# First layer of a conv-attention hybrid: q and k in one 128-column map, and maps and mix as fp32r triples

## The chip, the cores and the metric

One core of a Trainium2 chip runs the whole program in one launch. The time is the device time of that core in microseconds, as the median of several runs.

## The reference

The program is a chain of a convolutional attention layer, a two-way row recurrence, two attention layers with dense and expert layers behind them. Only the first layer is touched by the change:

```python
def _L0_conv_ref(x, w1, b1, w2, b2, w3, b3, alpha):
    n, c, h, w = x.shape                       # 4, 512, 16, 16
    xf = x.reshape(n, c, h * w)
    q = jnp.einsum('oc,bcp->bpo', w1, xf) + b1             # 64 channels
    k = jnp.einsum('oc,bcp->bop', w2, xf) + b2[:, None]    # 64 channels
    v = jnp.einsum('oc,bcp->bop', w3, xf) + b3[:, None]    # 512 channels
    attn = jax.nn.softmax(jnp.einsum('bpo,boq->bpq', q, k), axis=-1)
    out = jnp.einsum('bcj,bij->bci', v, attn)
    return (alpha[0] * out).reshape(n, c, h, w) + x
```

Four images of 256 pixels make 1024 tokens. The second layer, the row scan, then goes through the 16 rows of the image one after the other, down and up again.

## The kernel before

**The first layer.** x lies in `XT` as four chunks of 128 channels by 1024 tokens (`XTK[:, k, :]`), loaded by four DMAs. Each engine has its own instruction list, which it works through in order; semaphores (`l0_...` for this layer) tie the lists together.

TensorE (from line 617) first makes q and k: for each of the four chunks k, for w1 and w2 and for two halves of the tokens, one plain fp32 matmul of a 128x64 weight block against 128x512 of x, into the PSUM banks 0 to 3 (16 products). Then come eight tiles of v, 128 tokens by 512 channels each, four fp32 products to a tile, into the banks 4 to 7 in turn (line 639, recorded at the helper's line 610). After the second tile the scores are put in: eight products of q against k, into the banks 0 to 3. From the fifth tile on, a tile waits until the one four before it has left its bank (`l0_v_out`). Then TensorE flips the 16 blocks of the softmax (line 647, recorded at line 614) into the banks 4 to 7, and computes the mix: for four channel blocks and four images two products of 128x256 each (line 653), 32 in all. A plain fp32 matmul shows as two records in the trace. The row scan (line 668) follows on TensorE.

ScalarE (line 1018 on) adds the biases while it evicts q and k (line 1022), takes the eight exponentials with their sums (line 1026) once the negated maximum is there, and evicts the flipped blocks (line 1031). VectorE evicts the v tiles into `R` (line 1298), in between takes the maximum (line 1302) and scales the softmax by alpha over its sum (lines 1306 to 1308); behind the mix it adds the result to x (lines 1315 and 1319), which lets the row scan begin.

SyncE issues all loads in the order of lines 362 to 375: w1, w2, x, w3, constants, biases, then the weights of the second and third layer, among them `base_d` (line 375), which is used by the dense layer behind the second attention.

**Buffers.** `XT` and `WAB` share their memory with `XE` and `WE`, the fp32r views in which later layers keep the high and low parts of their operands; `WC` shares with `WCR`, `SC` with `SCR`. base_d is loaded into the last third of `WAB`.

**Triples.** Later layers already compute their products from parts: a ScalarE copy rounds an operand to fp32r (the high part), VectorE subtracts that from the operand (the low part), and `parted` (line 685) makes three matmuls of the two pairs: high by high, high by low, low by high.

Of the kernel before, what the change touches and what calls it, by code (L numbers as in the profile page):

```python
# [25 lines left out]
F32 = mybir.dt.float32  # L26
# [4 lines left out]
ALU = mybir.AluOpType  # L31
ACT = mybir.ActivationFunctionType
AX = mybir.AxisListType.X

P = 128
D = 512
KC = D // P
B, HH, WW = 4, 16, 16
PIX = HH * WW
T = B * PIX  # L40
NT = T // P
CR = 64
# [21 lines left out]
SMALL = {}  # L64
# [49 lines left out]
def build(nc, a):  # L114
    ctx = ExitStack()
    with ctx:
        def sb(name, shape, dt=F32):
            return ctx.enter_context(nc.sbuf_tensor(name, shape, dt))

        def sem(name):  # L120
            return ctx.enter_context(nc.semaphore(name))


        HALF = 12288
        with ExitStack() as place:
            WC = place.enter_context(nc.sbuf_tensor("WC", [P, 8192], F32))
        WCR = sb("WCR", [P, 8192], F32R)
        R = sb("R", [P, NT, D])
# [3 lines left out]
        SCR = sb("SCR", [P, 5120], F32R)  # L132
# [8 lines left out]
        token = sb("token", [P, max(NT2, NT3)], I32)  # L141
        ab3, ab3lb, neg_lb = (sb(n, [P, KC]) for n in ("ab3", "ab3lb", "neg_lb"))
        gidx = sb("gidx", [P, 4], I32)
        stat = sb("stat", [P, 6])
        mv = sb("mv", [P, 2, 2])
        rstd, rstd2 = sb("rstd", [P, 2]), sb("rstd2", [P, 2])
# [9 lines left out]
        with ExitStack() as place:  # L156
            XT = place.enter_context(nc.sbuf_tensor("XT", [P, KC * T], F32))
            WAB = place.enter_context(nc.sbuf_tensor("WAB", [P, 2 * HALF], F32))
# [3 lines left out]
        with ExitStack() as place:  # L162
            XE, WE = (place.enter_context(nc.sbuf_tensor(n, [P, w], F32R)) for n, w in (("XE", KC * T), ("WE", 2 * HALF)))
        PS = ctx.enter_context(nc.psum_tensor("PS", [P, 8, 512], F32))
# [5 lines left out]
        def small(name, j=0, n=1):  # L170
            return SMA[:, SMALL[name][0] + j:SMALL[name][0] + j + n]

        def chunks(ap, k=KC):
            return ap.rearrange("p (k n) -> p k n", k=k)


        w1_0, w2_0 = chunks(WC[:, 0:KC * CR]), chunks(WC[:, KC * CR:2 * KC * CR])
        w3_0 = chunks(WC[:, 512:512 + KC * D])
        wc_1 = chunks(WC[:, 2560:2560 + KC * D])
        XTK = chunks(XT[:, :])  # L180
        XT5 = XT[:, :].rearrange("p (k b h w) -> p k b h w", k=KC, b=B, h=HH)
        FB5 = H[:, :].rearrange("p (k b h w) -> p k b h w", k=KC, b=B, h=HH)
        q_0, k_0 = H[0:CR, 0:T], H[0:CR, T:2 * T]
        p_0 = chunks(H[:, 2 * T:4 * T], NT)
        pt_0 = WAB[:, 8192:8192 + 2 * T].rearrange("p (b j i) -> p b j i", b=B, j=2)

        xnt = [chunks(XE[:, 1024 * m:1024 * m + 1024]) for m in range(2)]
        kT = [chunks(XT[:, 2048 + 1024 * u:3072 + 1024 * u]) for u in range(2)]
# [19 lines left out]
        xh, xl = chunks(XH[:, :]), chunks(XL[:, :])  # L208
# [56 lines left out]
        ld_x = [sem(f"ld_x{k}") for k in range(KC)]  # L265
        ld_qk, ld_const, ld_l0, ld_l1, ld_a2, ld_base = (sem(n) for n in ("ld_qk", "ld_const", "ld_l0", "ld_l1", "ld_a2", "ld_base"))
        ld_a3, ld_rows3, ld_f, ld_s = (sem(n) for n in ("ld_a3", "ld_rows3", "ld_f", "ld_s"))
        made = sem("made")
        dve_own, pool_own, tick = sem("dve_own"), sem("pool_own"), sem("tick")
        l0_qk, l0_qk_out, l0_v, l0_v_out, l0_s, l0_nm, l0_e, l0_p, l0_t, l0_t_out, l0_o = (sem("l0_" + n) for n in (  # L270
            "qk", "qk_out", "v", "v_out", "s", "nm", "e", "p", "t", "t_out", "o"))
        row_in, row_mm, row_fb = sem("row_in"), sem("row_mm"), sem("row_fb")
# [2 lines left out]
        def sems(prefix, names):  # L275
# [16 lines left out]
                    v=lambda m, k: wqkv_p[m][:, k, 2 * D:3 * D], o=lambda m, k: wo_p[m][:, k, :], qb="qb2", kb="kb2"),  # L292
# [66 lines left out]

        @block.sync  # L360
        def _(sp):
            sp.dma_start(w1_0, a["w1"].rearrange("(k p) n -> p k n", p=P)).then_inc(ld_qk, 16)
            sp.dma_start(w2_0, a["w2"].rearrange("(k p) n -> p k n", p=P)).then_inc(ld_qk, 16)
            for k in range(KC):
                sp.dma_start(XTK[:, k, :].rearrange("p (b q) -> p b q", b=B),
                             a["x"].rearrange("b (k p) q -> k p b q", p=P)[k]).then_inc(ld_x[k], 16)
            sp.dma_start(w3_0, a["w3"].rearrange("(k p) n -> p k n", p=P)).then_inc(ld_l0, 16)
            sp.dma_start(CST[:, :], a["const"]).then_inc(ld_const, 16)
            sp.dma_start(SMA[:, :], a["small"]).then_inc(ld_const, 16)
            sp.dma_start(wc_1, a["wc"].rearrange("(k p) n -> p k n", p=P)).then_inc(ld_l1, 16)  # L370
            sp.dma_start(wqkv_2, a["wqkv2"].rearrange("(k p) n -> p k n", p=P)).then_inc(ld_a2, 16)
            sp.dma_start(wo_2, a["wo2"].rearrange("(k p) n -> p k n", p=P)).then_inc(ld_a2, 16)
            sp.dma_start(VB[:, :], a["vb2"].partition_broadcast(P)).then_inc(ld_a2, 16)
            sp.dma_start(OB[:, :], a["ob2"].partition_broadcast(P)).then_inc(ld_a2, 16)
            sp.dma_start(base_d, a["base_d"].rearrange("(k p) n -> p k n", p=P)).then_inc(ld_base, 16)
            def store_rows(l):

# [57 lines left out]
            last = table(sp, ordi, NT2 - 1, E2 - 1)  # L435
# [170 lines left out]
        def _(pe):  # L606
            def product(out, pairs):

                for n, (lhsT, rhs) in enumerate(pairs):
                    last = nc.tensor.matmul(out, lhsT, rhs, start=n == 0, stop=n == len(pairs) - 1)  # L610
                return last
# [2 lines left out]
                return nc.tensor.transpose(out, src, ident if ident_ is None else ident_)  # L614


            pe.wait_ge(ld_qk, 32)
            for k in range(KC):
                pe.wait_ge(ld_x[k], 16)
                for m, w in enumerate((w1_0, w2_0)):  # L620
                    for n in range(2):
                        last = nc.tensor.matmul(PS[0:CR, 2 * m + n, :], w[:, k, :], XTK[:, k, 512 * n:512 * n + 512],  # L622
                                                start=k == 0, stop=k == KC - 1)
                        if k == KC - 1:
                            last.then_inc(l0_qk, 1)
            pe.wait_ge(ld_l0, 16)
            for n in range(NT):
                if n == 2:

                    pe.wait_ge(l0_qk_out, 4)  # L630
                    for i in range(NT):
                        b = i // 2
                        last = product(PS[:, b, PIX * (i % 2):PIX * (i % 2) + PIX],
                                       [(q_0[:, P * i:P * i + P], k_0[:, PIX * b:PIX * b + PIX])])
                    last.then_inc(l0_s, 1)
                if n >= 4:
                    pe.wait_ge(l0_v_out, n - 3)
                product(PS[:, 4 + n % 4, :],
                        [(XTK[:, k, P * n:P * n + P], w3_0[:, k, :]) for k in range(KC)]).then_inc(l0_v, 1)

            pe.wait_ge(ld_const, 32)
            pe.wait_ge(l0_p, 1)
            pe.wait_ge(l0_v_out, NT)
            for b in range(B):
# [5 lines left out]
            pe.wait_ge(l0_t_out, B)  # L650
            for c in range(KC):
                for b in range(B):
                    last = product(PS[:, 2 * c + b // 2, PIX * (b % 2):PIX * (b % 2) + PIX],
                                   [(R[:, 2 * b + j, P * c:P * c + P], pt_0[:, b, j, :]) for j in range(2)])
                last.then_inc(l0_o, 1)


# [22 lines left out]
            for i in range(NT):  # L680
                for k in range(KC):
                    last = flip(PS[:, i, P * k:P * k + P], XTK[:, k, P * i:P * i + P])
                last.then_inc(tok_t, 1)

            def parted(high, low):

                return [(high[0], high[1]), (high[0], low[1]), (low[0], high[1])]

            def attention(l):
                s, A = att, ATT[l]  # L690
# [324 lines left out]
        @block.scalar  # L1015
        def _(act):

            act.wait_ge(ld_const, 32)
            for m, (dst, bias) in enumerate(((q_0, "b1"), (k_0, "b2"))):
                for n in range(2):  # L1020
                    act.wait_ge(l0_qk, 2 * m + n + 1)
                    nc.scalar.activation(dst[:, 512 * n:512 * n + 512], PS[0:CR, 2 * m + n, :], ACT.Identity,
                                         bias=small(bias)[0:CR, :]).then_inc(l0_qk_out, 1)
            act.wait_ge(l0_nm, 1)
            for i in range(NT):
                last = nc.scalar.activation(p_0[:, i, :], PS[:, i // 2, PIX * (i % 2):PIX * (i % 2) + PIX], ACT.Exp,
                                            bias=nm[:, i:i + 1], accum_out=sums[:, i:i + 1])
            last.then_inc(l0_e, 1)
            for b in range(B):
                act.wait_ge(l0_t, b + 1)  # L1030
                nc.scalar.activation(pt_0[:, b, :, :].rearrange("p j i -> p (j i)"), PS[:, 4 + b, :], ACT.Copy).then_inc(l0_t_out, 1)

            with act.Fori(0, HH - 1) as i:
                for k in range(KC):
# [249 lines left out]
        def _(dve):  # L1284
            own = Chain(dve, dve_own, tick)
            v = nc.vector
            dve.wait_ge(ld_const, 32)
            dve.wait_ge(made, 2)
            v.tensor_copy(identb[:, :], ident).then_inc(made, 1)
            v.tensor_copy(causalb[:, :], causal).then_inc(made, 1)  # L1290
# [1 line left out]
            own(v.tensor_scalar(ab3[:, :], small("b3", 0, KC), small("alpha"), None, ALU.mult))  # L1292
            own(v.tensor_tensor(ab3lb[:, :], ab3[:, :], small("lb", 0, KC), ALU.add))
            own(v.tensor_scalar(neg_lb[:, :], small("lb", 0, KC), -1.0, None, ALU.mult))
            def values_out(first, to):
                for i in range(first, to):
                    dve.wait_ge(l0_v, i + 1)
                    v.tensor_copy(R[:, i, :], PS[:, 4 + i % 4, :]).then_inc(l0_v_out, 1)

            values_out(0, 2)  # L1300
            dve.wait_ge(l0_s, 1)
            own(v.reduce_max(mx[:, 0:NT], PS[:, 0:4, :].rearrange("p b (t n) -> p (b t) n", t=2), AX))
            v.tensor_scalar(nm[:, 0:NT], mx[:, 0:NT], -1.0, None, ALU.mult).then_inc(l0_nm, 1)
            values_out(2, 5)
            dve.wait_ge(l0_e, 1)
            own(v.reciprocal(rinv[:, 0:NT], sums[:, 0:NT]))
            own(v.tensor_scalar(rinv[:, 0:NT], rinv[:, 0:NT], small("alpha"), None, ALU.mult))
            v.tensor_tensor(p_0, p_0, rinv[:, 0:NT].unsqueeze(2).to_broadcast([P, NT, PIX]), ALU.mult).then_inc(l0_p, 1)
            values_out(5, NT)
            for c in range(KC):  # L1310

                dve.wait_ge(l0_o, c + 1)
# [540 lines left out]
```

## Time and profile before

| | |
|---|---|
| runs | 1956.66, 1958.44, 1958.95 us; median 1958.44 |
| profiled execution | 1957.29 us, its span 1955.5 us |
| mean granted TensorE clock | 0.951 |
| busy: TensorE, weight loads | 1769.0 us (90%), 1465.5 us (75%) |
| busy: VectorE, ScalarE, GpSimd | 993.3 us (51%), 755.2 us (39%), 350.0 us (18%) |

The span runs from the first to the last instruction of the profiled execution; its time is a little longer, as what lies around the span is counted as well. Matmuls are pipelined, so a busy TensorE isn't one at its peak. The granted clock is the share of full speed that the chip's throttle let TensorE have.

### The profile page before, as it was taken

The numbers are of one execution on the slowest core, as the hardware profiler recorded it, in microseconds if no ns is written. First come the engines' busy times: TensorE is split into PE (matmuls) and PEld (weight loads), VectorE is DVE, ScalarE is ACT, GpSimd is POOL, SyncE is SP. The second block draws the span as 40 slices with busy tenths as digits, with TensorE's granted clock in tenths as the row PEclk, the third lists the DMA queues.
The fourth block names the chain that finished last, engine by engine and source line by source line (L and its number), as shares of the span: only waits on it lengthen the run. The fifth ranks groups of instructions, "written<-read, shape, count | busy, mean of one in ns | idle before, by whom it ended". The sixth has DMA issues, their size and how long they took to land.

```text
span 1955.5 us, 32499 instructions
## 1 busy us (share of the span) xinstructions
PE 1769.0 (90%) x9980; PEld 1465.5 (75%) x9981; DVE 993.3 (51%) x1841; ACT 755.2 (39%) x1587; POOL 350.0 (18%) x418
## 2 busy tenths in 40 slices
PE   8998899979989999999589996899899898999982
PEld 3898777758768888888467774688688787898871
DVE  2233555565644435454465556434463635455665
ACT  1230355543233324343345454444343234344451
POOL 0030100000221212232221104000000342344430
PEclk9999899989999999999789996899999999999995
DMA  6000000120033344445600020000400015445566
GB/s 239 0 0 0 1 1 1 66 76 1 1 118 142 150 161 160 161 150 198 226 7 1 1 108 22 1 1 1 189 32 1 0 21 171 161 165 192 198 211 226
DMA packets 75416, 174.14 MB, mean 89 GB/s; under 512 B 16288, under 2 KB 22592, under 8 KB 69696
## 3 DMA queue, kind: packets, MB, share of 16 engines
q1 hardware_dynamic: 64064, 141.45, 20.1%
q0 software_dynamic: 11264, 31.53, 4.7%
q8 instruction: 54, 0.88, 0.2%
q14 instruction: 34, 0.28, 0.1%
HBM read 150.87 MB, written 22.08 MB: 88 GB/s over the span
## 4 chain that ended last, share of the span: by engine, by line
PE 77%; DVE 12%; ACT 4%; DMA 3%; issue 2%; POOL 1%; DVEq 0%; SPq 0%; ACTq 0%; POOLq 0%
PE PS L610 25%; PE PS L948 18%; PE PS L968 9%; PE PS L910 9%; PE PS L614 6%; PE PS L668 6%; PE PS L736 2%; PE PS L766 2%; DVE R L1369 2%; ACT SC L1081 2%; DVE mx L1429 1%; DVE SC L1440 1%; DVE SC L1517 1%; PE PS L622 1%; DVE XL L1524 1%
## 5 line engine op out<-in xcount | busy, mean ns | idle before, releaser
L948 PE MATMUL PS<-WE,XE 128*128 128x512 f32 (+1 forms) x1944 | 398.5, 363 | 8.6 <-DVE WE L1712 7.3
L948 PEld LDWEIGHTS PS<-WE,XE 128*128 128x128 f32 x1944 | 341.0, 190 | 50.2 <-issue 9.0
L610 PE MATMUL PS<-XH,GU 128*128 128x512 f32 x864 | 280.2, 393 | 14.1 <-DVE XL L1524 9.6
L614 PE MATMUL PS<-CST,SC 128*128 128x128 f32 (+2 forms) x1149 | 179.1, 292 | 76.5 <-DVE SC L1404 26.7
L614 PEld LDWEIGHTS PS<-CST,SC 128*128 128x128 f32 (+2 forms) x1149 | 141.2, 149 | 114.5 <-issue 39.3
L968 PE MATMUL PS<-WE,XE 128*128 128x512 f32 (+1 forms) x855 | 215.2, 403 | 11.8 <-DVE WE L1712 6.7
L1712 DVE TENSOR_TENSOR WE<-WC,WE 128x704 fp32r<-128x704 f32 (+2 forms) x144 | 191.4, 1369 | 64.6 <-ACT WE L1203 42.0
L910 PE MATMUL PS<-DN,HID 128*128 128x512 f32 x840 | 202.3, 390 | 3.4 <-DVE HID L1696 3.2
L610 PEld LDWEIGHTS PS<-XH,GU 128*128 128x128 f32 x864 | 163.8, 190 | 50.0 <-DVE XL L1524 9.9
L968 PEld LDWEIGHTS PS<-WE,XE 128*128 128x128 f32 (+1 forms) x855 | 158.6, 191 | 45.5 <-DVE WE L1712 7.5
L910 PEld LDWEIGHTS PS<-DN,HID 128*128 128x128 f32 x840 | 157.3, 188 | 37.5 <-DVE HID L1696 5.0
L610 PE MATMUL PS<-XL,GU 128*128 128x512 f32 x432 | 169.4, 392 | 0.0
L1081 ACT ACTIVATE SC<-PS,nm 128x256 f32<-128x256 f32 (+1 forms) x256 | 111.0, 446 | 106.2 <-DVE nm L1430 106.2
L1219 ACT ACTIVATE SC<-PS 128x512 f32<-128x512 f32 (+1 forms) x81 | 40.9, 531 | 221.2 <-PE PS L948 219.7
L1203 ACT ACTIVATE WE<-WC 128x704 fp32r<-128x704 f32 (+1 forms) x96 | 106.7, 1160 | 41.2 <-PE PS L948 21.4
L1733 DVE TENSOR_TENSOR SC<-PS,SC 128x512 f32<-128x512 f32 (+1 forms) x81 | 47.4, 607 | 148.2 <-ACT SC L1219 146.8
L668 PE MATMUL PS<-XT,WC 128*128 x960 | 111.2, 276 | 2.1 <-DVE XT L1336 0.4
L668 PEld LDWEIGHTS PS<-XT,WC 128*128 128x128 f32 x960 | 109.6, 192 | 3.9 <-issue 3.6
L610 PE MATMUL PS<-XE,WE 128*128 128x256 f32 x640 | 100.0, 292 | 7.5 <-DVE XE L1409 5.8
L1696 DVE TENSOR_TENSOR HID<-SC,HID 128x512 fp32r<-128x512 f32 x70 | 48.5, 692 | 105.8 <-ACT HID L1190 105.7
L610 PEld LDWEIGHTS PS<-XE,WE 128*128 128x128 f32 x640 | 88.7, 196 | 16.7 <-DVE XE L1409 7.8
L538 POOL DMA_INDIRECT slot_dst<-choice,H x48 | 53.4, 1112 | 245.7 <-DVE H L1617 231.6
(213 smaller groups left out, 2353.2 us busy)
## 6 DMA issues: line engine op xcount, KB each, us to landing
WC<-in_e_gu SPq DMA_DIRECT2D x16, 2048.0 KB, 8.4
WC<-in_e_gu SPq DMA_DIRECT2D x32, 704.0 KB, 4.2
WC<-in_e_d SPq DMA_DIRECT2D x16, 1024.0 KB, 7.2
WC<-in_e_d SPq DMA_DIRECT2D x16, 512.0 KB, 4.0
WAB<-ytok SPq DMA_DIRECT2D x8, 1024.0 KB, 12.3
WAB<-in_s_w SPq DMA_DIRECT2D x1, 5632.0 KB, 15.9
WAB<-in_base_gu SPq DMA_DIRECT2D x4, 1024.0 KB, 6.1
xrows<-SC SPq DMA_DIRECT2D x16, 256.0 KB, 2.5
```

The costliest lines, as they stand in the source:

```text
L538: nc.gpsimd.indirect_dma_start(out=slot_dst[l], out_offset=bass.IndirectOffsetOnAxis(ap=posi[:, t, j:j + 1], axis=0), in_=choice[:, j, t:t ...
L610: last = nc.tensor.matmul(out, lhsT, rhs, start=n == 0, stop=n == len(pairs) - 1)
L614: return nc.tensor.transpose(out, src, ident if ident_ is None else ident_)
L668: mm = nc.tensor.matmul(PS[:, o, 0:B * WW], wc_1[:, k, P * o:P * o + P], XT5[:, k, :, bass.ds(h, 1), :], start=k == 0, stop=k == KC - 1, s ...
L910: last = nc.tensor.matmul(PS[:, 4 + i, :], lhsT, rhs, start=f == 0 and n == 0, stop=f == nf - 1 and n == 2)
L948: last = nc.tensor.matmul(PS[:, 2 * blk + part, 0:bw], lhsT, rhs, start=k == 0 and m == 0, stop=k == KC - 1 and m == 2)
L968: last = nc.tensor.matmul(PS[:, 7, :], lhsT, rhs, start=m == 0 and p == 0, stop=m == 1 and p == len(pairs) - 1)
L1081: last = nc.scalar.activation(PR[:, n % 2, h, 0:w], two_banks(n)[:, h, 0:w], ACT.Exp, bias=nm[:, c:c + 1], scale=SCALE, accum_out=sums[:, ...
L1203: nc.scalar.activation(e_gu[l][0][:, 2 * h + k, :], e_in[l][h][:, k, :], ACT.Copy).then_inc(s[f"hi{h}"], 1)
L1696: v.tensor_tensor(hid_l[c % 2], hid[:, c % 2, :], hid_h[c % 2].bitcast(F32), ALU.subtract).then_inc(s["hl"], 1)
L1712: v.tensor_tensor(dst, full, high.bitcast(F32), ALU.subtract).then_inc(s[name], 1)
L1733: v.tensor_tensor(h_e[:, blk, 0:bw], PS[:, 2 * blk + 1, 0:bw], sg_e[:, blk, 0:bw], ALU.mult).then_inc(s["hh"], 1)
```

## The change

Each operand of the first layer's maps and of its mix is split into a high and a low part, and each fp32 product becomes three fp32r matmuls. w1 and w2 stand side by side as one 128-column weight block, so that q comes out on partitions 0 to 63 and k on 64 to 127 of one PSUM bank. The bias of k is therefore loaded once more, onto partitions 64 to 127. v leaves PSUM in two steps, a ScalarE copy (high part) and a VectorE subtraction (low part), and so do the flipped blocks of the softmax. The scores stay plain fp32. The parts lie in `WE`, `WCR` and `SCR`; one of them takes the place of base_d, whose load now waits for the end of the mix. `parted` moves up and is unchanged.

```diff
-        w1_0, w2_0 = chunks(WC[:, 0:KC * CR]), chunks(WC[:, KC * CR:2 * KC * CR])
-        w3_0 = chunks(WC[:, 512:512 + KC * D])
+        w12_0, w3_0 = WC[:, 0:512], WC[:, 512:512 + KC * D]
+        w12_p = [WE[:, 8192:8704], WCR[:, 0:512]]
+        w3_p = [WE[:, 8704:10752], WCR[:, 512:2560]]
+        x_p = [WE[:, HALF + 4096 * m:HALF + 4096 * m + 4096] for m in range(2)]
+        v_p = [chunks(SCR[:, 0:4096], NT), chunks(WE[:, HALF + 8192:HALF + 12288], NT)]
...
-        pt_0 = WAB[:, 8192:8192 + 2 * T].rearrange("p (b j i) -> p b j i", b=B, j=2)
+        pt_p = [part.rearrange("p (b j i) -> p b j i", b=B, j=2) for part in (WCR[:, 4608:6656], WE[:, 8192:10240])]
...
         @block.sync
...
+            b2 = SMALL["b2"][0]
+            sp.dma_start(b2_high[CR:2 * CR, :], a["small"][0:CR, b2:b2 + 1], allow_slow_non_contiguous=True).then_inc(ld_const, 16)
...
+            sp.wait_ge(l0_o, KC)
             sp.dma_start(base_d, a["base_d"].rearrange("(k p) n -> p k n", p=P)).then_inc(ld_base, 16)
...
         @block.tensor
...
+            w12, w3, x = ([chunks(part) for part in parts] for parts in (w12_p, w3_p, x_p))
             for k in range(KC):
-                pe.wait_ge(ld_x[k], 16)
-                for m, w in enumerate((w1_0, w2_0)):
-                    for n in range(2):
-                        last = nc.tensor.matmul(PS[0:CR, 2 * m + n, :], w[:, k, :], XTK[:, k, 512 * n:512 * n + 512],
-                                                start=k == 0, stop=k == KC - 1)
-                        if k == KC - 1:
-                            last.then_inc(l0_qk, 1)
-            pe.wait_ge(ld_l0, 16)
+                pe.wait_ge(l0_xl, k + 1)
+                if k == 0:
+                    pe.wait_ge(l0_wl, 1)
+                for n in range(2):
+                    at = slice(512 * n, 512 * n + 512)
+                    for m, (lhsT, rhs) in enumerate(parted((w12[0][:, k, :], x[0][:, k, at]), (w12[1][:, k, :], x[1][:, k, at]))):
+                        last = nc.tensor.matmul(PS[:, n, :], lhsT, rhs, start=k == 0 and m == 0, stop=k == KC - 1 and m == 2)
+                    if k == KC - 1:
+                        last.then_inc(l0_qk, 1)
...
-                product(PS[:, 4 + n % 4, :],
-                        [(XTK[:, k, P * n:P * n + P], w3_0[:, k, :]) for k in range(KC)]).then_inc(l0_v, 1)
-
-            pe.wait_ge(ld_const, 32)
+                tok = slice(P * n, P * n + P)
+                for k in range(KC):
+                    if n == 0:
+                        pe.wait_ge(l0_wl, k + 2)
+                    for m, (lhsT, rhs) in enumerate(parted((x[0][:, k, tok], w3[0][:, k, :]), (x[1][:, k, tok], w3[1][:, k, :]))):
+                        last = nc.tensor.matmul(PS[:, 4 + n % 4, :], lhsT, rhs, start=k == 0 and m == 0, stop=k == KC - 1 and m == 2)
+                last.then_inc(l0_v, 1)
+
+            pe.wait_ge(ld_const, 48)
...
-                    last = product(PS[:, 2 * c + b // 2, PIX * (b % 2):PIX * (b % 2) + PIX],
-                                   [(R[:, 2 * b + j, P * c:P * c + P], pt_0[:, b, j, :]) for j in range(2)])
+                    last = product(PS[:, 2 * c + b // 2, PIX * (b % 2):PIX * (b % 2) + PIX], [one for j in range(2) for one in parted(
+                        *((v_p[m][:, 2 * b + j, P * c:P * c + P], pt_p[m][:, b, j, :]) for m in range(2)))])
...
         @block.scalar
         def _(act):
...
+            act.wait_ge(ld_qk, 32)
+            nc.scalar.activation(w12_p[0], w12_0, ACT.Copy).then_inc(l0_wh, 1)
+            for k in range(KC):
+                at = slice(T * k, T * k + T)
+                act.wait_ge(ld_x[k], 16)
+                nc.scalar.activation(x_p[0][:, at], XT[:, at], ACT.Copy).then_inc(l0_xh, 1)
+            act.wait_ge(ld_l0, 16)
+            for k in range(KC):
+                at = slice(D * k, D * k + D)
+                nc.scalar.activation(w3_p[0][:, at], w3_0[:, at], ACT.Copy).then_inc(l0_wh, 1)
+            act.wait_ge(ld_const, 48)
+            for n in range(2):
+                act.wait_ge(l0_qk, n + 1)
+                nc.scalar.activation(q_0[:, 512 * n:512 * n + 512], PS[0:CR, n, :], ACT.Identity, bias=small("b1")[0:CR, :]).then_inc(l0_qk_out, 1)
+                nc.scalar.activation(k_0[:, 512 * n:512 * n + 512], PS[CR:2 * CR, n, :], ACT.Identity,
+                                     bias=b2_high[CR:2 * CR, :]).then_inc(l0_qk_out, 1)
+
+            def values_high(first, to):
+                for i in range(first, to):
+                    act.wait_ge(l0_v, i + 1)
+                    nc.scalar.activation(v_p[0][:, i, :], PS[:, 4 + i % 4, :], ACT.Copy).then_inc(l0_vh, 1)
+
+            values_high(0, 3)
             act.wait_ge(l0_nm, 1)
...
             last.then_inc(l0_e, 1)
+            values_high(3, NT)
             for b in range(B):
                 act.wait_ge(l0_t, b + 1)
-                nc.scalar.activation(pt_0[:, b, :, :].rearrange("p j i -> p (j i)"), PS[:, 4 + b, :], ACT.Copy).then_inc(l0_t_out, 1)
+                nc.scalar.activation(pt_p[0][:, b, :, :].rearrange("p j i -> p (j i)"), PS[:, 4 + b, :], ACT.Copy).then_inc(l0_th, 1)
...
         @block.vector
...
+            def less(dst, full, high):
+                return v.tensor_tensor(dst, full, high.bitcast(F32), ALU.subtract)
+
+            dve.wait_ge(l0_wh, 1)
+            less(w12_p[1], w12_0, w12_p[0]).then_inc(l0_wl, 1)
+            for k in range(KC):
+                at = slice(T * k, T * k + T)
+                dve.wait_ge(l0_xh, k + 1)
+                less(x_p[1][:, at], XT[:, at], x_p[0][:, at]).then_inc(l0_xl, 1)
+            for k in range(KC):
+                at = slice(D * k, D * k + D)
+                dve.wait_ge(l0_wh, k + 2)
+                less(w3_p[1][:, at], w3_0[:, at], w3_p[0][:, at]).then_inc(l0_wl, 1)
...
-            def values_out(first, to):
+            def values_low(first, to):
                 for i in range(first, to):
-                    dve.wait_ge(l0_v, i + 1)
-                    v.tensor_copy(R[:, i, :], PS[:, 4 + i % 4, :]).then_inc(l0_v_out, 1)
-
-            values_out(0, 2)
+                    dve.wait_ge(l0_vh, i + 1)
+                    less(v_p[1][:, i, :], PS[:, 4 + i % 4, :], v_p[0][:, i, :]).then_inc(l0_v_out, 1)
+
+            values_low(0, 2)
             dve.wait_ge(l0_s, 1)
...
-            values_out(2, 5)
+            values_low(2, 3)
             dve.wait_ge(l0_e, 1)
...
-            values_out(5, NT)
+            values_low(3, NT)
+            for b in range(B):
+                dve.wait_ge(l0_th, b + 1)
+                less(pt_p[1][:, b, :, :].rearrange("p j i -> p (j i)"), PS[:, 4 + b, :],
+                     pt_p[0][:, b, :, :].rearrange("p j i -> p (j i)")).then_inc(l0_t_out, 1)
```

## Rows read from the trace of the kernel before

**Rows 1.** The page: chain that ended last, shares of the span.

```profile
PE 77%; DVE 12%; ACT 4%; DMA 3%; issue 2%; POOL 1%; DVEq 0%; SPq 0%; ACTq 0%; POOLq 0%
```

**Rows 2.** The chain from 0 to 23.5: start, duration, what.

```profile
1.76 4.67 DMA XT<-in_x
6.56 16.87 PE PS L622 x32
```

**Rows 3.** The chain from 22 to 75.

```profile
23.43 31.52 PE PS L610 x80
...
55.81 0.65 PE PS L614 x4
...
58.60 14.08 PE PS L610 x64
```

**Rows 4.** Windows of TensorE, the scores: us, busy (records), granted clock, DMA share, GB/s.

```profile
30.30:34.07 3.77, 3.77 (x17) 1.00 0.55 212
```

**Rows 5.** fp32r matmuls of later layers: two pieces of the chain, one timeline row.

```profile
445.63 2.72 PE PS L910 x12
236.70 3.06 PE PS L610 x24
200.14 13.30 PE L610 MATMUL PS<-XE,WE 128*128 128x256 f32 x96 [1.41 <-DVE XE L1409]
```

**Rows 6.** Single lines: shortest/median/longest ns, first and last start, shape.

```profile
L1041 ACT ACTIVATE WE<-WAB x8: 1040/1042/1042, 124.7 to 131.3; 128x1024 fp32r<-128x1024 f32 x8
L1388 DVE TENSOR_TENSOR WCR<-WC,WE x8: 1215/1218/1226, 956.1 to 985.1; 128x1024 fp32r<-128x1024 f32 x8
L1064 ACT ACTIVATE XE<-PS x8: 597/597/598, 196.4 to 334.7; 128x512 fp32r<-128x512 f32 x8
L1409 DVE TENSOR_TENSOR XE<-PS,XE x8: 678/684/692, 197.5 to 335.4; 128x512 fp32r<-128x512 f32 x8
```

**Rows 7.** Loads: issue and landing of x and w3, constants there, 4-byte load.

```profile
L365 SPq DMA_DIRECT2D XT<-in_x x4: 499/507/508, 1.8 to 3.4; - x4
DMA to landing us min/median/max: 4.7/5.9/7.1
L367 SPq DMA_DIRECT2D WC<-in_w x1: 1275/1275/1275, 3.9 to 3.9; - x1
DMA to landing us min/median/max: 9.6/9.6/9.6
14.52 0.23 DVE L1289 CAST identb<-CST 128x128 bf16<-128x128 f32 x1 [14.40 <-DMA SMA<-in_small]
H<-slot_dst SPq DMA_DIRECT2D x1, 11.5 KB, 3.9
```

**Rows 8.** Timeline of ScalarE and VectorE in the first layer.

```profile
20.94 1.28 ACT L1022 ACT_TABLE_LOAD   x1 [20.81 <-PE PS L622]
36.71 0.47 ACT L1026 ACTIVATE H<-PS,nm 128x256 f32<-128x256 f32 x1 [12.07 <-DVE nm L1303]
40.23 0.24 ACT L1026 ACTIVATION_READ_ACCUMULATOR H<-PS,nm 128x1 f32 x1
45.29 0.19 DVE L1306 RECIPROCAL rinv<-sums 128x8 f32<-128x8 f32 x1
45.78 2.29 DVE L1308 TENSOR_TENSOR H<-H,rinv 128x2048 f32<-128x2048 f32 x1
56.48 2.06 ACT L1031 ACTIVATE WAB<-PS 128x512 f32<-128x512 f32 x4 [16.01 <-PE PS L614]
```

**Rows 9.** Windows of TensorE: the mix, and the second attention's start; columns as above.

```profile
58.60:72.68 14.08, 14.08 (x66) 1.00 0.00 0
196.00:197.00 1.00, 0.33 (x4) 0.91 0.00 0
200.14:203.20 3.06, 3.06 (x14) 0.50 0.00 0
```

**Rows 10.** Longest waits in SyncE's queue: us, times, longest.

```profile
SPq L426 <- PE PS L610: 357.2, 1, 357.2
```

More of the change, by code:

```diff
@@ L143, in build @@
         gidx = sb("gidx", [P, 4], I32)
+        b2_high = sb("b2_high", [P, 1])
         stat = sb("stat", [P, 6])
@@ L269, in build @@
         dve_own, pool_own, tick = sem("dve_own"), sem("pool_own"), sem("tick")
+        l0_xh, l0_xl, l0_wh, l0_wl, l0_vh, l0_th = (sem("l0_" + n) for n in ("xh", "xl", "wh", "wl", "vh", "th"))
         l0_qk, l0_qk_out, l0_v, l0_v_out, l0_s, l0_nm, l0_e, l0_p, l0_t, l0_t_out, l0_o = (sem("l0_" + n) for n in (
@@ L361, in _ @@
         def _(sp):
-            sp.dma_start(w1_0, a["w1"].rearrange("(k p) n -> p k n", p=P)).then_inc(ld_qk, 16)
-            sp.dma_start(w2_0, a["w2"].rearrange("(k p) n -> p k n", p=P)).then_inc(ld_qk, 16)
+            for m, w in enumerate(("w1", "w2")):
+                sp.dma_start(chunks(w12_0)[:, :, CR * m:CR * m + CR], a[w].rearrange("(k p) n -> p k n", p=P)).then_inc(ld_qk, 16)
             for k in range(KC):
@@ L366, in _ @@
                              a["x"].rearrange("b (k p) q -> k p b q", p=P)[k]).then_inc(ld_x[k], 16)
-            sp.dma_start(w3_0, a["w3"].rearrange("(k p) n -> p k n", p=P)).then_inc(ld_l0, 16)
+            sp.dma_start(chunks(w3_0), a["w3"].rearrange("(k p) n -> p k n", p=P)).then_inc(ld_l0, 16)
             sp.dma_start(CST[:, :], a["const"]).then_inc(ld_const, 16)
             sp.dma_start(SMA[:, :], a["small"]).then_inc(ld_const, 16)
+            b2 = SMALL["b2"][0]
+            sp.dma_start(b2_high[CR:2 * CR, :], a["small"][0:CR, b2:b2 + 1], allow_slow_non_contiguous=True).then_inc(ld_const, 16)
             sp.dma_start(wc_1, a["wc"].rearrange("(k p) n -> p k n", p=P)).then_inc(ld_l1, 16)
@@ L614, in flip, with parted @@
                 return nc.tensor.transpose(out, src, ident if ident_ is None else ident_)
-            pe.wait_ge(ld_qk, 32)
+            def parted(high, low):
+                return [(high[0], high[1]), (high[0], low[1]), (low[0], high[1])]
+            w12, w3, x = ([chunks(part) for part in parts] for parts in (w12_p, w3_p, x_p))
             for k in range(KC):
-                pe.wait_ge(ld_x[k], 16)
-                for m, w in enumerate((w1_0, w2_0)):
-                    for n in range(2):
-                        last = nc.tensor.matmul(PS[0:CR, 2 * m + n, :], w[:, k, :], XTK[:, k, 512 * n:512 * n + 512],
-                                                start=k == 0, stop=k == KC - 1)
-                        if k == KC - 1:
-                            last.then_inc(l0_qk, 1)
-            pe.wait_ge(ld_l0, 16)
+                pe.wait_ge(l0_xl, k + 1)
[7 more added lines that the diff above has]
+                        last.then_inc(l0_qk, 1)
             for n in range(NT):
@@ L683, in _ @@
                 last.then_inc(tok_t, 1)
-            def parted(high, low):
-                return [(high[0], high[1]), (high[0], low[1]), (low[0], high[1])]
             def attention(l):
@@ L1016, in _ @@
         def _(act):
[L1018 to L1023, printed above, removed]
+            act.wait_ge(ld_qk, 32)
[19 more added lines that the diff above has]
+            values_high(0, 3)
             act.wait_ge(l0_nm, 1)
@@ L1286, in _ @@
             v = nc.vector
-            dve.wait_ge(ld_const, 32)
+            def less(dst, full, high):
[10 more added lines that the diff above has]
+                less(w3_p[1][:, at], w3_0[:, at], w3_p[0][:, at]).then_inc(l0_wl, 1)
+            dve.wait_ge(ld_const, 48)
             dve.wait_ge(made, 2)
```

## The prediction

> **What bounds the kernel now.** I read the chain that ended last first: three quarters of the span are TensorE matmuls, so time comes out only where TensorE works less or waits less [rows 1]. The change touches the first layer alone, so next I read the chain for the start of the span. There TensorE waits for the first quarter of x, which has landed at 6.43, and then works without a wait that counts: the q and k maps from 6.56 to 23.43 (32 matmul records in 16.87 us), then 64 records of the v map with 16 of the scores between them (31.52 us, to 54.95), the flips of the softmax from 55.81 on, and the mix from 58.60 to 72.68 (64 records in 14.08 us) [rows 2, 3]. A plain fp32 matmul leaves two records here. Behind the mix the row scan of the second layer follows at once. Everything from x to the mix is one chain on TensorE; VectorE and ScalarE lie beside it but for some 3 us around the flips. The mark to compare is therefore the end of the mix, 72.68.
>
> **What one matmul costs on either path.** The scores take 3.77 us [rows 4], so the v map has 31.52 - 3.77 = 27.75 us for 64 records: 0.434 us each, 0.867 us a product, 3.47 us a tile. The 32 records of q and k would take 13.9 us at that rate; they took 16.87, so 3.0 us were lost, which is 6.0 us at half the rate (1.2 in place of 2.4 GHz): the array began slow, and was fast from about 6.56 + 6.0 = 12.5. An fp32r matmul of 128x512 took 2.72 / 12 = 0.227 us, one of 128x256 took 3.06 / 24 = 0.1275 us [rows 5]. A triple is thus 0.68 us where the fp32 product was 0.867; at 256 columns it is 0.383 where it was 14.08 / 32 = 0.440. The work on TensorE becomes: q and k 24 x 0.227 = 5.4 (they also share one map, 8 products in place of 16), v 96 x 0.227 = 21.8, mix 96 x 0.1275 = 12.2; together 39.4 in place of 16.87 + 27.75 + 14.08 = 58.7. That is 19.3 us less work; what follows takes 8 us of it away again.
>
> For the 256-column matmul the Trainium skill ("TensorE: Matmul & The Clock Gate", section "Back-to-back issue gap") gives columns / 2.4 GHz plus 2.5 ns, 0.109 us, which would make the mix 10.5 us; the rows here say 0.1275, and the rows decide.
>
> **Start: x must first be split.** ScalarE casts each quarter of x (128x1024) in 1.042 us, and VectorE subtracts in 1.218 [rows 6]. The first quarter is there at 6.43, so high at 7.5, low at 8.75, TensorE at 8.85 in place of 6.56. The parts of w1 and w2 (about 0.6 and 0.7, as a 128x512 eviction takes) fit before, and so does ScalarE's table load of 1.28 [rows 8], which moves to the front of the queue. The last quarter lands at 3.4 + 7.1 = 10.5 [rows 7]; high follows at 11.6, low at 12.85. TensorE starts at the low clock again, 0.45 us a matmul and 2.7 a quarter, so it is slower than the supply of 1.2 and isn't starved. With the same 6.0 us at half rate it has done 13.3 of 24 matmuls at 14.85; 10.7 x 0.227 follow: **q and k end at 17.3** in place of 23.43. Bounds: fast after 3.1 us, the least low stretch that a row shows whole [rows 9], gives 15.9; slow throughout gives 8.85 + 24 x 0.45 = 19.7.
>
> The w3 load lands at 3.9 + 9.6 = 13.5 [rows 7]. ScalarE casts its four quarters by 16.0 (0.6 each), VectorE subtracts by 16.8, the first by 14.9; v starts at 17.3 without a wait. These casts stand on ScalarE ahead of the evictions of q and k, which now also wait for one more load on the constants' semaphore. The constants are there at 14.5 [rows 7]; the nearest row of a load in 4-byte pieces (2944 of them against 64 here) landed in 3.9 us on an idle queue, so b2_high is 0 to 4 us behind. The evictions, about 0.6 each, end at 17.3 + 2 x 0.6, or at 18.5 + 2.4 = 20.9 at the late bound; the scores need them at 22.7. Reading partitions 64 to 127 into 0 to 63 shows in no row: I take the plain eviction, and have 1.8 us of slack or more. So both cost nothing as long as two v tiles (5.4 us) cover them. SP's later loads move by that one issue; the first of them to be used is wc_1, at the row scan.
>
> **Middle.** v0 and v1 to 22.7, scores to 26.5, v2 to 29.2. From the end of the scores to the first exponential it took 36.71 - 34.07 = 2.64 [rows 4, 8], so the negated maximum is there at 29.1; but on ScalarE the exponentials now stand behind the high part of v2, 29.3 to 29.9. Exponentials 36.71 to 40.47 = 3.76, then reciprocal to scaled p 45.29 to 48.07 = 2.78 [rows 8]: p is ready at 36.5, the low part of v3 at 37.2. TensorE needs that only for v7, which begins at 26.5 + 5 x 2.72 = 40.1. That leaves VectorE 2.9 us. v7 ends at 42.8. Its eviction is now two steps, 0.597 on ScalarE and 0.684 on VectorE [rows 6], in place of one: **flips at 44.2**, before 55.81.
>
> From the flips to the mix it took 58.60 - 55.81 = 2.79, four evictions on ScalarE in 2.06 [rows 3, 8]. Now VectorE subtracts behind each: first eviction done at 1.3, four times 0.684, so 4.05. **Mix at 48.2.**
>
> **Mix.** TensorE has then done nothing but 16 flips between 42.8 and 48.2. Before, the same stretch was 54.95 to 58.60 and the granted clock stayed 1.00 through the mix [rows 9]. Later, between row scan and second attention, a stretch with little but eight flips in it ended in a fall in the 197th us (0.91, then 0.50), and the maps behind it ran at 0.50 for their first 3 us [rows 9]. The new stretch, 5.4 us, is longer than the 3.65 that was survived, and nearer to the sparse stretch that was not. I take the fall, and the row for it is the very shape of the mix: 96 fp32r matmuls of 128x256 begun at 0.50 took 13.30 us [rows 5]. The mix ends at 61.5; without the fall, 12.2, it ends at 60.4.
>
> The Trainium skill ("TensorE: Matmul & The Clock Gate", section "Why this matters for your kernels") warns that idle gaps between bursts of matmuls send the array back to the lower clock; the trace agrees at the 197th us.
>
> **Behind it.** The row scan starts 72.68 - 61.5 = **11.2 us earlier**. Nothing after it is tied to the absolute time: wqkv and wo are loaded under the first layer, base_d now leaves SP after the mix instead of at 15 us, but the next thing in SP's queue waits 357 us for the second attention's values anyway [rows 10], and base_d is wanted behind those.
>
> **The sum.** The profiled execution took 1957.29, 1.15 below the median of the runs. 1957.29 - 11.2 = 1946.1; as a median, 1947.2, and I say 1947.0. Clock falls at the starts of later stages can shift by a us or two each way, some 2 us in all. The range goes from 1942.5 (early rise 1.4, no fall 1.1, 2 from later stages) to 1953.0 (slow q and k 2.4, a second table load 1.3, 2 from later stages).
>
> **Rivals.**
> - *The clock stays up at the mix* (chance 0.25): the gap is only partly idle, flips run in it. 1946.0.
> - *VectorE and ScalarE become the bound in the middle* (0.09). Two casts and two subtractions replace one copy, in strict order with the softmax. It decides once the low part of v3 is later than 40.1, 2.9 us after my figure; each us beyond is lost. A second table load before the exponentials and the slow q and k would take 3.7 of the gain: 1950.7. Against it: durations from like shapes, all close together.
> - *Slower: the array keeps the low clock through the first layer* (0.04). Each us at 1.2 GHz loses half. q and k to 19.7, two v tiles 10.9, scores 7.5, six tiles 32.7, some 6 to the mix and 24.5 for it: 101 against 72.68, so 28 slower, 1986. The gain is used up once the low clock lasts about 22 us longer than I let it. Against it: q and k, and the maps at 200, got out of the low clock within some 3 to 6 us of dense matmuls, and the mix held 1.00 for all its 14 us [rows 2, 9].
> - *The gain is given back behind the row scan* (0.04): some load would have to bind there at a fixed time. But the loads behind the row scan leave SP on waits for work [rows 10], so they move with it; 1957.
> - That fp32r isn't the cheap path for these shapes is excluded by [rows 5], which are the same shapes.
>
> **Chances.** Mine 0.58, 1947.0. Faster by over 0.2% (3.9 us, about what a measurement of this kernel can tell from no change) takes in the first two rivals: 0.92; within 0.2% 0.04; slower 0.04.
>
> **What would show it.** Right: the first matmul near 8.9, q and k done near 17.3, scores near 22.7, flips near 44, mix near 48, row scan near 61.5, and the granted clock below 1.00 in the first 3 us of the mix. Wrong: v7 waiting for VectorE; a second table load; evictions of q or k ending after v1; a granted clock of 0.50 in the v tiles; or the row scan 11 us earlier and the end not.

## The result, and the profile after

The changed kernel took 1944.12 us (median; 1943.21 to 1946.07) beside 1958.7 for the kernel before, a ratio of 0.993 with a 95% interval of 0.9918 to 0.9943; timed again on another occasion the ratio was 0.9935 (0.9921 to 0.9948). The profiled span is 1941.4 us in place of 1955.5.

The chain of the changed kernel up to the row scan (start, duration, what), to be read beside [rows 2, 3]:

```profile
6.55 1.06 ACT WE L1037
...
7.64 1.24 DVE WE L1321
...
8.92 8.09 PE PS L637 x24
17.00 5.56 PE PS L656 x24
22.56 3.65 PE PS L618 x16
26.21 16.86 PE PS L656 x72
...
44.56 0.64 PE PS L622 x4
...
45.86 2.49 DVE WE L1321 x4
...
48.40 11.57 PE PS L618 x96
59.97 15.10 PE PS L686 x133
```

The split of x is the new head of the chain, a cast and a subtraction. The map of q and k now ends at 17.00 (23.43 before), the six last v tiles take 16.86 us, and the new step in the evictions shows between 43.07 and 44.56 and again as VectorE's 2.49 us ahead of the mix. The mix ends at 59.97, 12.7 us before its old place.

What the second step of the evictions does stands in the timeline of ScalarE and VectorE:

```profile
29.22 0.60 ACT L1052 ACTIVATE SCR<-PS 128x512 fp32r<-128x512 f32 x1 [6.02 <-PE PS L656]
29.84 0.47 ACT L1057 ACTIVATE H<-PS,nm 128x256 f32<-128x256 f32 x1
36.35 1.28 DVE L1321 TENSOR_TENSOR WE<-PS,SCR 128x512 fp32r<-128x512 f32 x2
43.72 0.69 DVE L1321 TENSOR_TENSOR WE<-PS,SCR 128x512 fp32r<-128x512 f32 x1 [2.08 <-ACT SCR L1052]
45.23 2.06 ACT L1063 ACTIVATE WCR<-PS 128x512 fp32r<-128x512 f32 x4 [1.54 <-PE PS L622]
```

The exponentials do stand behind the high part of the third tile (29.22, then 29.84), and the low part of the fourth, the first of the two at 36.35, is done near 37, ahead of the last tile. So VectorE was not the bound there.

Behind the first layer something else moved. Of the flips after the row scan, the row of the kernel before is from the timeline over 184 to 204, that of the changed kernel from the one over 168 to 205 (start, duration):

```profile
186.59 5.35 PE L614 MATMUL PS<-CST,XT 128*128 128x128 f32 x32 [0.71 <-DVE XT L1336]
```

```profile
172.04 3.71 PE L622 MATMUL PS<-CST,XT 128*128 128x128 f32 x32 [0.59 <-DVE XT L1387]
183.95 13.52 PE L618 MATMUL PS<-XE,WE 128*128 128x256 f32 x96 [1.41 <-DVE XE L1460]
```

The flips start 14.55 us earlier, not 12.7, and take 1.6 us less, so the next layer's maps start 16.2 us earlier (200.14 before [rows 5]). The end of the span is 14.1 us earlier. Three questions follow: which part of the change wins the first layer's 12.7, what the 3.5 us behind it are, and why the low clock that was forecast for the mix did not come.

### The profile page after: what moved, and what is told of

Same layout as the page of the kernel before. It is cut to its first block, busy times and chain, and to the rows that moved or that the text cites. A ratio compares the mean times of both kernels' runs of the same rounds, so it can differ in the third digit from the quotient of the medians.

```text
span 1941.4 us, 32642 instructions
## 1 busy us (share of the span) xinstructions
PE 1750.4 (90%) x10036; PEld 1469.2 (76%) x10037; DVE 1004.3 (52%) x1854; ACT 767.0 (40%) x1604; POOL 347.5 (18%) x418
## 4 chain that ended last, share of the span: by engine, by line
PE 76%; DVE 12%; ACT 4%; DMA 3%; issue 2%; POOL 1%; DVEq 0%; SPq 0%; POOLq 0%; ACTq 0%
PE PS L618 23%; PE PS L962 17%; PE PS L982 9%; PE PS L924 9%; PE PS L686 6%; PE PS L622 6%; PE PS L750 2%; PE PS L780 2%; DVE R L1420 2%; ACT SC L1113 2%; DVE mx L1480 1%; PE PS L656 1%; DMA WC<-in_e_gu 1%; DVE SC L1491 1%; DVE SC L1568 1%
## 5 line engine op out<-in xcount | busy, mean ns | idle before, releaser
L618 PE MATMUL PS<-XH,GU 128*128 128x512 f32 x864 | 280.3, 393 | 14.1 <-DVE XL L1575 9.6
```

## The experiments

**The fused map alone, in plain fp32.** `e_fuse_fp32` is the kernel before with this:

```diff
-                for m, w in enumerate((w1_0, w2_0)):
-                    for n in range(2):
-                        last = nc.tensor.matmul(PS[0:CR, 2 * m + n, :], w[:, k, :], XTK[:, k, 512 * n:512 * n + 512],
+                for n in range(2):
+                    last = nc.tensor.matmul(PS[:, n, :], w12_0[:, k, :], XTK[:, k, 512 * n:512 * n + 512],
```

> q and k in one 128-column map, but in plain fp32, and all else as before. Theory (the fused map alone carries half of the gain): 8 products in place of 16; with the low clock until 12.5 as before, 16 records take 5.9 us for 6.9 of them and 4.0 for the rest, so the map ends at 16.5 in place of 23.4; everything behind moves by 6.9, the mix ends at 65.8, the time is some 6.9 us below the kernel before (ratio 0.9965). Rival (the gain needs the triples, since the loads of x pace the map): the map ends at 20 or later and the time falls by less than 3.5 us.

The chain of this kernel:

```profile
6.65 9.99 PE PS L624 x16
16.64 31.33 PE PS L613 x80
...
51.61 14.08 PE PS L613 x64
65.69 9.32 PE PS L670 x82
```

The map ends at 16.64 and the mix at 65.69, both as the theory said; the ratio is 0.9966 (0.9951 to 0.9981), some 7 us. Half of the first layer's gain needs no fp32r.

**Triples everywhere but in q and k.** `e_qk_fp32` is the changed kernel with:

```diff
-                pe.wait_ge(l0_xl, k + 1)
+                pe.wait_ge(ld_x[k], 16)
...
-                    for m, (lhsT, rhs) in enumerate(parted((w12[0][:, k, :], x[0][:, k, at]), (w12[1][:, k, :], x[1][:, k, at]))):
-                        last = nc.tensor.matmul(PS[:, n, :], lhsT, rhs, start=k == 0 and m == 0, stop=k == KC - 1 and m == 2)
+                    last = nc.tensor.matmul(PS[:, n, :], chunks(w12_0)[:, k, :], XTK[:, k, at], start=k == 0, stop=k == KC - 1)
```

> The changed kernel with q and k in one 128-column map in plain fp32, straight from the loaded x and weights; v and the mix stay triples. Theory (for q and k the triples bring nothing beyond the fused map, since the split delays the start by 2.3 us): the map starts at 6.6 in place of 8.9 and ends at 16.6, within 0.5 us of the changed kernel; the mix ends at 59.5 to 60, the time is that of the changed kernel within 0.2%. Rival (the triples carry the gain of q and k): the map ends later by 2 us or more.

```profile
6.62 9.15 PE PS L636 x16
15.77 5.55 PE PS L656 x24
...
47.16 13.11 PE PS L618 x96
```

The map ends at 15.77, earlier than with triples, and the ratio, 0.9929 (0.9913 to 0.9946), is that of the changed kernel. Part of the early end is chance: the spacing of the matmuls went from 0.85 to 0.43 us at 10.9 here and at 12.6 in `e_fuse_fp32`, where the same map ended at 16.64. For q and k the triple is worth nothing on top of the fused map: what it saves on TensorE the split of x takes at the start. Triples on two separate maps were not tried. The mix took 13.11 us here, to which I come back.

**The mix in plain fp32.** `e_mix_fp32` is the changed kernel with the mix, and the evictions of v and of the flips, as before:

```diff
-                    less(v_p[1][:, i, :], PS[:, 4 + i % 4, :], v_p[0][:, i, :]).then_inc(l0_v_out, 1)
+                    v.tensor_copy(R[:, i, :], PS[:, 4 + i % 4, :]).then_inc(l0_v_out, 1)
...
-                    last = product(PS[:, 2 * c + b // 2, PIX * (b % 2):PIX * (b % 2) + PIX], [one for j in range(2) for one in parted(
-                        *((v_p[m][:, 2 * b + j, P * c:P * c + P], pt_p[m][:, b, j, :]) for m in range(2)))])
+                    last = product(PS[:, 2 * c + b // 2, PIX * (b % 2):PIX * (b % 2) + PIX],
+                                   [(R[:, 2 * b + j, P * c:P * c + P], pt_0[:, b, j, :]) for j in range(2)])
```

> The changed kernel with the mix back in plain fp32, and with it the evictions of v and of the flips as before (one VectorE copy, one ScalarE copy). Theory (the triple in the mix wins 2.5 us on TensorE and loses 1.7 of them to the second step of the evictions): last v tile to flips 0.9 in place of 1.5, flips to mix 2.8 in place of 3.8, mix 14.1 in place of 11.6, so the mix ends 0.9 us later, at 60.8. Rival (the eviction in two steps is hidden): mix ends 2.5 us later, at 62.4. VectorE's list is four instructions shorter ahead of the scan: if place matters there, the gap of 0.13 us a row can come back, worth 3.4 us with the flips behind, which is told apart by looking at the end of the mix alone.

```profile
17.49 5.55 PE PS L657 x24
...
47.20 14.08 PE PS L619 x64
61.28 13.77 PE PS L687 x121
```

The mix ends 61.28 - 17.49 = 43.8 us after the end of the q and k map, in the changed kernel 59.97 - 17.00 = 43.0: 0.8 us, as the theory said. The triple wins 2.5 us in the mix and gives 1.7 back while TensorE waits for the second step. The ratio is 0.9942 (0.9924 to 0.996), which can't be told from the changed kernel's. Behind the scan the flips took 3.71 us, so they did not slow down again with the shorter list.

The 12.7 us of the first layer can now be divided. One map in place of two wins 7.0: the mix of `e_fuse_fp32` ends at 65.69, that of the kernel before at 72.68. From the end of that map to the end of the last v tile, `e_fuse_fp32` takes 31.3 us, and `e_mix_fp32` and the changed kernel take 26.1: the triple in v wins 5.3. The triple in the mix wins 0.8, and in the profile of the changed kernel the map as a triple ended 0.4 later than as plain fp32 in `e_fuse_fp32`; together that is 12.7.

**The two kernels once more.** `c_before` and `c_after` are the kernels as they stand.

> The kernel before, profiled once more. It tells apart two theories of the 1.6 us less in the row scan and of the 1.6 us less in the flips behind it. If both belong to the program, the upward half of the scan again shows a gap of 0.13 us a row on TensorE and the flips behind it again run at 0.50 (5.4 us). If they are chance of one execution, one or both differ here.

> The changed kernel, profiled once more. If its clock at the mix and the tight rows of the scan belong to the program, the mix again takes 11.6 us at 1.00, the upward half of the scan has no gap per row, and the flips behind take 3.7 us. If the clock at the mix is chance, this execution can show the fall that was forecast: mix near 13.3 us, granted clock at 0.50 in its first 3 us.

In `c_before` the flips behind the scan took 5.38 us again, in `c_after` 3.71; the mix of `c_after` took 11.58 us. In single lines of the upward half of the scan, VectorE's idle time that nothing in the profile explains ("issue", us and times) is the same in both executions of the kernel before, and is here for the first of them:

```profile
L1336 DVE SCALAR_TENSOR_TENSOR XT<-PS,neg_lb,H x60: 282/283/286, 130.2 to 186.2; 128x64 f32 x60
...
  issue: 6.8, 30
```

In the changed kernel it is:

```profile
L1387 DVE SCALAR_TENSOR_TENSOR XT<-PS,neg_lb,H x60: 283/284/286, 117.9 to 171.7; 128x64 f32 x60
...
  issue: 2.2, 14
```

Twice a row in place of once VectorE starts an instruction late, and the row's last eviction is what TensorE waits for. The chain of the kernel before has a gap between the rows:

```profile
136.19 3.76 PE PS L668 x32
139.94 0.13 issue
140.07 3.76 PE PS L668 x32
```

In the chain of the changed kernel the same half is one piece:

```profile
118.61 52.85 PE PS L686 x448
```

So the 3.5 us belong to the program, though neither loop was changed.

**The kernel before, with its loop moved.** `e_shift` adds only instructions ahead of the loop in VectorE's list, and the small tile that they write; `e_shift13t` is the same kernel, timed, and `e_shift4` has four memsets.

```diff
+            for i in range(13):
+                v.memset(pad[:, i:i + 1], 0.0)
             dve.wait_ge(ld_const, 32)
```

> The kernel before with 13 tiny memsets at the head of VectorE's list, as many instructions as the change adds there; they run while VectorE waits for the constants. Theory (the gap of 0.13 us a row comes from where the loop's instructions lie in VectorE's list): the gap goes or changes, the upward half of the scan takes 53 us or less in place of 54.7. Rival (chance of an execution, or something else in the change): the gap stays at 0.13 and the first layer and the scan are as before.

> The kernel before with 13 tiny memsets at the head of VectorE's list, now timed. Theory (the 3.5 us that scan and flips lost less are independent of the first layer and stay to the end): ratio 0.998, some 3.5 us below the kernel before, with the upward scan again without its gap. Rival (the later stages, which scatter by some 5 us from execution to execution, swallow it): within 0.1% of the kernel before.

> The kernel before with 4 memsets in place of 13. If any shift of the loop cures the gap, the upward scan shows none; if the place decides, it can be 0.13 us a row again or something between, while the first layer is as before to 1.5 us.

From `e_shift`, the same single line, and the flips behind it:

```profile
L1339 DVE SCALAR_TENSOR_TENSOR XT<-PS,neg_lb,H x60: 282/283/285, 129.1 to 182.9; 128x64 f32 x60
...
  issue: 2.2, 14
```

```profile
183.24 3.71 PE L615 MATMUL PS<-CST,XT 128*128 128x128 f32 x32 [0.59 <-DVE XT L1339]
```

The gap is gone, and with it the slow flips, with a first layer that does the same work as before. With four memsets the gap is gone as well (issue 3.9 us, 14 times), and the flips take 3.71. That a tile was added is not the likely cause: `e_fuse_fp32` adds a smaller one at the same place and no instruction to VectorE's list, and kept the gap (issue 6.8 us, 30 times) and the slow flips (5.38). The place of VectorE's loop in its list costs or gives 3.5 us between the mix and the next layer's maps; the change moved it.

The timed ratio of `e_shift13t` is 0.9985 (0.9976 to 0.9994), some 3 us. It may not all be due to the loop, as the first map also ended earlier in the three profiles with memsets (21.74 to 22.84, against 23.27 and 23.43 in the two of the kernel before). Nor does it decide against the rival, that the later stages swallow the gain: the interval leaves out 1, but its upper end lies within the 0.1% that the rival allows. How much of the 3.5 us stays to the end is open.

**The wait ahead of the mix, made longer.** `e_gap` is the changed kernel with:

```diff
                 dve.wait_ge(l0_th, b + 1)
+                if b == B - 1:
+                    v.memset(R[:, :, :], 0.0)
```

> The changed kernel with one memset of 128x4096 put ahead of the last subtraction before the mix, so that the stretch in which TensorE has only the flips is longer by the memset (2 to 4.5 us). Theory (the clock falls once the sparse stretch is long enough; 5.4 us was not): with 7.4 us or more the mix begins at the low clock, granted 0.50 in its first 3 us, and takes some 13.3 us. Rival (something else than the length decides, such as the flips in it): the clock stays at 1.00 and the mix takes 11.6 us.

Windows of TensorE in this kernel (us, busy and records, granted clock, DMA share, GB/s):

```profile
46.00:48.00 2.00, 0.87 (x8) 1.00 0.00 0
48.00:50.00 2.00, 0.00 (x0) 0.72 0.00 0
50.00:52.00 2.00, 0.00 (x0) 0.50 0.00 0
...
54.00:56.00 2.00, 2.00 (x11) 0.50 0.00 0
...
58.00:60.00 2.00, 2.00 (x15) 0.72 0.00 0
60.00:62.00 2.00, 2.00 (x20) 1.00 0.00 0
```

The clock fell to 0.50 in the window from 48 to 50; its mean of 0.72 there places the fall at about 48.9. TensorE had ended its last v matmul at 43.44 and its last flip at 46.87, and then waited. The mix, from 52.99, took 14.31 us, 1 us more than expected. In `e_qk_fp32`, where the stretch was 5.3 us long as in the changed kernel, the granted clock was 0.68 in the first 3 us of the mix. It still stood at 1.00 when the mix began, and fell a microsecond later, while TensorE was at dense work again:

```profile
47.16:50.20 3.04, 3.04 (x18) 0.68 0.00 0
47.16:48.00 0.84, 0.84 (x7) 1.00 0.00 0
48.00:49.00 1.00, 1.00 (x8) 0.63 0.00 0
49.00:50.00 1.00, 1.00 (x6) 0.50 0.00 0
```

The changed kernel itself held 1.00 through the mix in its first profile, and its mix took 11.57, 11.58 and 11.58 us in three profiles. So of four profiles with some 5.3 us of flips and waiting, three kept the clock and one lost it; in the one profile with the longer wait it fell while TensorE still waited. What decides at 5.3 us was not tried.

**The order of the flips.** `e_flips_in` lets TensorE's list hide the evictions: the first image's flips ahead of the last v tile, and the mix image by image (ScalarE's and VectorE's lists are ordered to match).

```diff
+                if n < NT - 2:
+                    continue
+                if n == NT - 2:
+                    pe.wait_ge(ld_const, 48)
+                    pe.wait_ge(l0_p, 1)
+                for b in ((0,) if n == NT - 2 else range(1, B)):
+                    pe.wait_ge(l0_v_out, 5 + b)
...
-            pe.wait_ge(l0_t_out, B)
             for c in range(KC):
                 for b in range(B):
+                    if c == 0:
+                        pe.wait_ge(l0_t_out, b + 1)
```

> The changed kernel with TensorE's list reordered: the first image's flips stand ahead of the last v tile, the next two behind it without a wait for its eviction, and the mix of the first channel block begins image by image. Theory (the 5.4 us between last v tile and mix is a wait on evictions that this order hides): last v tile ends at 43.6, the mix begins near 45.6 in place of 48.4 and ends near 57.2, 2.8 us earlier; the time is 2.8 us below the changed kernel. Rival (the evictions of the last tile and of four flips on ScalarE and VectorE are the bound, in whatever order): the mix begins after 47.5 or waits within its first block for as long.

```profile
40.30 2.79 PE PS L656 x12
...
44.49 0.66 PE PS L622 x4
45.15 11.31 PE PS L618 x96
56.46 18.59 PE PS L689 x163
```

The mix begins at 45.15 and ends at 56.46, 3.5 us before the changed kernel's; 0.4 of that is the map, which ended at 16.59. The ratio is 0.9909 (0.9892 to 0.9925).

**Both together.** `e_best` has the fp32 map of q and k and the new order of the flips; `c_after_t` is the changed kernel, timed beside it.

> The fused q and k map in plain fp32 together with the reordered flips and the mix begun image by image; v and mix as triples. Theory: the two are on different stretches and add up: q and k end near 16 in place of 17, the mix ends near 56, some 4 us below the changed kernel; ratio to the kernel before near 0.991. Rival (the fp32 map only moves a wait to the w3 parts, so nothing adds to the reordering): v's first tile waits for VectorE's parts of w3, and the mix ends no earlier than 56.5.

> The changed kernel again, timed on the same chip as the combined version: ratio 0.992 to 0.994 to the kernel before, mix ending near 60, at 1.00 or, if the clock falls in the 5.4 us ahead of it, near 61.5.

`e_best` took 1939.47 us, `c_after_t` 1943.25 on the same chip; the ratios to the kernel before are 0.9908 (0.9893 to 0.9924) and 0.9935. The mix of `e_best` ends at 56.53, no earlier than in `e_flips_in`: the two do not add up. The rival's number was right, its reason was not: the only waits of TensorE in that stretch are for x and, 0.5 us, for an eviction; none is for the parts of w3. The map of q and k ended at 16.67 here, at 15.77 in `e_qk_fp32`: the moment at which the matmuls reach the faster pace at the start (12.6 and 10.9) moves it by about as much as the form of the matmul. All runs of `e_best` (1937.21 to 1940.54) lie below all of `c_after_t` (1940.92 to 1946.09). `e_flips_in`, timed on another occasion, has an interval that overlaps that of the changed kernel a little; it can't be told from `e_best`.

## Why the prediction was right, and where steps missed

The forecast was 1947.0 (1942.5 to 1953.0); measured were 1944.12 and 1943.25. By its steps:

- **The start.** Map begun at 8.85, measured 8.92; ended at 17.3, measured 17.00. The half rate at the start lasted a little shorter than taken, until about 13.9 in place of 14.85. It shows in the spacing of the matmuls, 0.43 us and then 0.23; the granted clock's rows read 1.00 there. In six profiles with this map the end lay between 16.46 and 17.49, so 0.3 us is within that scatter. The lower bound took the 3.06 us of [rows 9] for a whole low stretch; the granted clock was below 1.00 there from the 197th to the 204th us. What the step did not see is that the fused map alone does as much (`e_fuse_fp32`, 16.64): the forecast counted fusing and triples as one.
- **The middle.** Scores at 22.7, flips at 44.2, mix at 48.2; measured 22.56, 44.56 and 48.40. The rival of VectorE and ScalarE as the bound did not come about. The two steps of the evictions cost what was worked out.
- **The mix.** Here the forecast chose wrongly between two cases it had named: no fall of the clock came, 11.57 us in place of 13.30. The reading that 5.4 us is nearer to the stretch that ended in a fall was too sure; `e_qk_fp32` and `e_gap` show the fall at the same and at a longer stretch, so at this length it could have come. The price without the fall, 12.2 us, was 0.7 too high as well: the 24 matmuls of [rows 5] took 3.06 us with a slower first one (0.22) and the end of the last one counted in, 96 in a row take 0.1205 each.
- **Behind it.** "Nothing after it is tied to the absolute time" held, but it did not follow that nothing changes: scan and flips took 3.5 us less, for the place of VectorE's loop (`e_shift`, `e_shift13t`). The sum had no term for it.
- **The end.** 12.7 in the first layer and 3.5 behind make 16.2 at the second attention, and 14.1 at the end of the span. VectorE's slot table for the last expert stage still starts 16.2 us earlier in the mean: at 1606.0 and 1605.2 in two profiles of the kernel before, at 1590.3, 1588.8 and 1589.0 in three of the changed kernel. From there to the end, the fourteen profiles of this study took 348.7 to 354.3 us whatever the first layer did, so a single span can hide or add several us. The spans of the same five profiles differ by 16.0 in the mean, while the ratio stands for 13.7 (11 to 16). That is not explained. One part may lie at the start: in five profiles that run the first layer of the kernel before unchanged, the mix ended between 70.99 and 72.68, and the profile compared here is the latest of them.
- **Luck.** The mix and the place of the loop were missed in the same direction, and the forecast of 11.2 us became 16.2 at the second attention. Had all of it shown in the timed runs, 1958.44 - 16.2 = 1942.2 would lie just outside the range. That the measured time lies inside is in part luck.

The Trainium skill's gap for a matmul of 256 columns by itself, 0.109 us ("TensorE: Matmul & The Clock Gate", "Back-to-back issue gap"), lies below what the runs show: the mix ran at 0.1205 a matmul. The Trainium skill's warning of idle gaps between bursts of matmuls ("TensorE: Matmul & The Clock Gate", "Why this matters for your kernels") agrees with `e_gap`, where the granted clock fell to 0.50 ahead of the mix.

## What to carry to other kernels

Before splitting operands to get cheaper passes, look for outputs narrower than the array: one 128-column map in place of two of 64 brought as much here for q and k as the map and its triples together, without a split at the head of the chain. A triple pays where its evictions are covered (5.3 us for v), and gives most of its gain back where TensorE waits for the extra step (0.8 us left of 2.5 for the mix); reordering TensorE's list over that wait was worth 3 us more. And when a change of one stage moves another that shares nothing with it, profile a version with nothing but a few idle instructions added before looking for a cause in the data flow.

## What the runs showed of the hardware that was not expected

An unchanged loop on VectorE ran with 0.13 us more a row, depending on how many instructions stood ahead of it: issue gaps of 6.8 us in 30 places in the kernel before, 2.2 us in 14 with 13 memsets ahead, 3.9 us in 14 with four. Why the place matters stays open. In all profiles with the gap the flips behind the scan ran slow (5.35 to 5.38 us, granted 0.50 at 187 to 189 in the kernel before), in all without it they took 3.71.
